# A two-layer gated cross-attention block: new instruction orders and loads, and a bias added in PSUM

### Which function is being tuned?

```python
x = x + tanh(g_xattn[0]) * xattn0(layernorm(x), ctx, ctx)      # 16 heads, 77 keys, D = 256
x = x + tanh(g_ffn[0])   * ffn0(layernorm(x))
x = x + tanh(g_xattn[1]) * xattn1(layernorm(x), ctx)
x = x + tanh(g_ffn[1])   * moe1(layernorm(x))                  # top 1 of 8 experts

def bitlinear(x, w, b):                                        # ffn0
    xq = act_quant(rmsnorm(x))        # 8-bit steps by the row's largest value
    wq = weight_quant(w)              # ternary, by the mean of |w|
    return einsum('bsd,fd->bsf', xq, wq) + b
h = gelu(bitlinear(x, w1, b1), approximate=False)              # F = 1024
return bitlinear(h, w2, b2)
```

### What does the change do?

Four things change. The bias b1 is loaded as two rows, on partitions 0 and 32, and added in PSUM: VectorE computes 1/undo, TensorE turns it into rows, ScalarE copies them to SBUF, and a one-row fp32 product of 1/undo and b1 opens each PSUM group of the first feed-forward product; gelu then reads PSUM with undo as its scale. The loads change: wo0 goes ahead of w1, b1's load is smaller, and the expert weights wait for the first heads. The sums of |w1| move from ScalarE to VectorE. The lists of all engines have new orders, with loads of ScalarE's tables ahead of the first gelu and of the second attention's exponentials; several VectorE steps use scalar_tensor_tensor in place of tensor_scalar.

```diff
-        b1_sb = sb("b1_sb", [P, F])
+        b1_sb = sb("b1_sb", [2 * STRIPE, HALF])
...
             sp.dma_start(wv0_sb[:, :, :].rearrange("p c n -> p (c n)"), wv0).then_inc(s_wv0, 16)
+            sp.dma_start(wo0_sb[:, :, :].rearrange("p c n -> p (c n)"), wo0).then_inc(s_wo0, 16)
...
-            sp.dma_start(wo0_sb[:, :, :].rearrange("p c n -> p (c n)"), wo0).then_inc(s_wo0, 16)
+            for half in range(2):
+                sp.dma_start(b1_sb[half * STRIPE:half * STRIPE + 1, :],
+                             b1[half * HALF:(half + 1) * HALF].rearrange("(a f) -> a f", a=1)).then_inc(s_b1, 16)
...
-            sp.dma_start(b1_sb[:, :], b1.partition_broadcast(P)).then_inc(s_small, 16)
...
+            sp.wait_ge(A0[0].s_headsT, 1)
             for c, done in enumerate((s_ew0, s_ew1)):
                 sp.dma_start(ew[:, c, :, :].rearrange("p e n -> p (e n)"), experts[c]).then_inc(done, 16)
...
+            def undo_turn(f):
+                pe.wait_ge(f.s_undo, 2)
+                pe.transpose(f.banks[2][0:2 * STRIPE, 0:P], f.undo[:, 1:2].to_broadcast([P, 2 * STRIPE]), ident).then_inc(f.s_undo_psum, 1)
+
             def hidden(f):
+                pe.wait_ge(f.s_undo_row, 1)
+                pe.wait_ge(s_b1, 32)
+                for half in range(2):
+                    row = slice(half * STRIPE, half * STRIPE + 1)
+                    pe.matmul(f.banks[1 + half][:, :], f.undo_row[row, :], b1_sb[row, :], start=True, stop=False,
+                              tile_position=(half * STRIPE, 0))
                 pe.wait_ge(f.s_xqT, 1)
...
-                                       start=(k == 0), stop=(k == C - 1))
+                                       start=False, stop=(k == C - 1))
...
             pe.wait_ge(s_consts, 16)
-            keys(0, [banks[1][2 + o][:, 0:KEYS] for o in range(C)])
             query_turn(A0[0])
             keep_warm(1, banks[1][1])
+            keys(0, [banks[1][2 + o][:, 0:KEYS] for o in range(C)])
             query(A0[0])
-            keep_warm(2, banks[1][1])
+            keep_warm(3, banks[1][1])
+            scores(A0[0])
             query_turn(A0[1])
-            keep_warm(1, banks[1][1])
-            scores(A0[0])
-            query(A0[1])
             pe.wait_ge(s_k[0], C)
             values(0, banks[1][3])
+            keep_warm(1, banks[1][1])
+            query(A0[1])
+            max_turn(A0[0])
             scores(A0[1])
-            max_turn(A0[0])
             turned_scores(A0[0])
...
             exp_sums(A0[0])
+            weight_sum(0, banks[0][2][:, D:D + PIECES])
             weigh(A0[0])
             attn_out(A0[0])
-            weight_sum(0, banks[0][0][:, 0:PIECES])
-            weight_sum(1, banks[0][1][:, 0:PIECES])
...
+            ff_turn(FF[0])
+            undo_turn(FF[0])
             pe.wait_ge(s_mean[0], 1)
-            ff_turn(FF[0])
-            pe.wait_ge(s_mean[1], 1)
             hidden(FF[0])
             pe.wait_ge(A0[1].s_x_out, 1)
+            weight_sum(1, banks[1][3][:, D:D + PIECES])
+            ff_turn(FF[1])
+            undo_turn(FF[1])
+            hidden(FF[1])
+            pe.wait_ge(s_mean[1], 1)
             values(1, banks[1][3][:, 0:D])
-            ff_turn(FF[1])
-            hidden(FF[1])
...
             max_turn(A1[0])
+            scores(A1[1])
             turned_scores(A1[0])
-            scores(A1[1])
             max_turn(A1[1])
+            turned_scores(A1[1])
             exp_sums(A1[0])
             weigh(A1[0])
-            turned_scores(A1[1])
             attn_out(A1[0])
...
             def gelu(f, half):
-                act.wait_ge(f.s_hid, half + 1)
+                act.wait_ge(f.s_undo, 1)
+                act.wait_ge(f.s_h_psum, half + 1)
                 at = slice(half * HALF, (half + 1) * HALF)
-                nc.scalar.activation(f.hid[:, at], f.hid[:, at], ACT.Gelu).then_inc(f.s_gel, 1)
+                nc.scalar.activation(f.hid[:, at], f.banks[1 + half][:, :], ACT.Gelu, scale=f.undo[:, 0:1]).then_inc(f.s_gel, 1)
...
             ff_turned(FF[0])
+            undo_turned(FF[0])
+            act.wait_ge(s_fixed, 3)
+            nc.scalar.activation(table[:, 0:1], ones[:, 0:1], ACT.Gelu)
             key_copy()
...
             gelu(FF[1], 1)
+            nc.scalar.activation(table[:, 2:3], ones[:, 0:1], ACT.Exp)
             square(FF[1], 0)
...
-                V.tensor_scalar(a.centred[:, :], a.x_in[:, :], a.mean_var[:, 0:1], a.rstd[:, 0:1],
-                                ALU.subtract, ALU.mult).then_inc(a.s_stats, 1)
+                V.scalar_tensor_tensor(a.centred[:, :], a.x_in[:, :], a.mean_var[:, 0:1],
+                                       a.rstd[:, 0:1].to_broadcast([P, D]), ALU.subtract, ALU.mult).then_inc(a.s_stats, 1)
...
+            def weight_abs(i):
+
+                dve.wait_ge(s_w1, 16)
+                half = PIECES // 2
+                V.tensor_reduce(abs_sum[:, 0, half * i:half * (i + 1)],
+                                w12[:, 0, half * i * PW:half * (i + 1) * PW].rearrange("p (a n) -> p a n", a=half), AX.X,
+                                ALU.add, apply_absolute_value=True).then_inc(s_abs[0], 1)
...
-            def hidden(f, half):
-                dve.wait_ge(f.s_h_psum, half + 1)
...
-                V.scalar_tensor_tensor(f.hid[:, at], f.banks[1 + half][:, :], f.undo[:, 0:1], b1_sb[:, at],
-                                       ALU.mult, ALU.add).then_inc(f.s_hid, 1)
+                dve.wait_ge(f.s_undo, 1)
+                V.reciprocal(f.undo[:, 1:2], f.undo[:, 0:1]).then_inc(f.s_undo, 1)
...
             row_max(A0[1])
+            weight_abs(0)
+            weight_abs(1)
             for o in range(C):
                 sums_inverted(A0[0], o)
             heads(A0[0])
+            weight_mean(0, banks[0][2][:, D:D + PIECES])
             attn_out(A0[0])
-            weight_mean(0, banks[0][0][:, 0:PIECES])
```

More of the change, by code:

```diff
@@ L117, in __init__ @@
         self.undo = sb(n + "undo", [P, 2])
+        self.undo_row = sb(n + "undo_row", [2 * STRIPE, P])
         self.xm = sb(n + "xm", [P, D])
@@ L139, in __init__ @@
         self.s_h_psum = sem(n + "h_psum")
-        self.s_hid = sem(n + "hid_ready")
+        self.s_undo_psum = sem(n + "undo_row_psum")
+        self.s_undo_row = sem(n + "undo_row_ready")
         self.s_gel = sem(n + "gelus_and_squares")
@@ L278, in flamingo_kernel @@
                              "small_loaded"))
-        SMALL = 5 * 16
+        SMALL = 4 * 16
+        s_b1 = sem("b1_loaded")
         s_fixed = sem("fixed_ready")
@@ L450, in weight_sum @@
                 pe.wait_ge(s_fixed, 3)
-                pe.wait_ge(s_abs[n], PIECES)
-                pe.wait_ge(A0[0].s_sums_inv, C)
+                pe.wait_ge(s_abs[n], (2, PIECES)[n])
                 pe.matmul(dst, ones[:, :], abs_sum[:, n, :], start=True, stop=True).then_inc(s_abs_psum[n], 1)
@@ L677, in ff_turned, with undo_turned @@
                 copy(f.xqT[:, :, :].rearrange("p c s -> p (c s)"), f.banks[0][:, 0:D], bias=-MAGIC).then_inc(f.s_xqT, 1)
+            def undo_turned(f):
+                act.wait_ge(f.s_undo_psum, 1)
+                copy(f.undo_row[:, :], f.banks[2][0:2 * STRIPE, 0:P]).then_inc(f.s_undo_row, 1)
             def gate_tanh():
@@ L722, in _ @@
             turned(A0[1])
+            value_copy(0, banks[1][3])
             query(A0[1])
-            value_copy(0, banks[1][3])
             max_turned(A0[0])
@@ L728, in _ @@
             soft(A0[0], 1)
-            weight_abs(0, 0)
+            gate_tanh()
+            weight_abs(1, 0)
             soft(A0[1], 0)
             soft(A0[1], 1)
[L732 to L736, removed]
             weight_abs(1, 1)
             weight_abs(1, 2)
-            weight_abs(1, 3)
             ternary(0, 0)
@@ L743, in _ @@
             ternary(0, 3)
+            weight_abs(1, 3)
             ff_turned(FF[0])
+            undo_turned(FF[0])
+            act.wait_ge(s_fixed, 3)
+            nc.scalar.activation(table[:, 0:1], ones[:, 0:1], ACT.Gelu)
             key_copy()
@@ L749, in _ @@
             gelu(FF[0], 1)
-            value_copy(1, banks[1][3][:, 0:D])
             ff_turned(FF[1])
+            undo_turned(FF[1])
             square(FF[0], 0)
-            expert_high(0)
-            expert_high(1)
             square(FF[0], 1)
@@ L759, in _ @@
             hidden_turned(FF[0])
+            value_copy(1, banks[1][3][:, 0:D])
             gelu(FF[1], 1)
+            nc.scalar.activation(table[:, 2:3], ones[:, 0:1], ACT.Exp)
             square(FF[1], 0)
-            expert_high(2)
-            expert_high(3)
+            expert_high(0)
             square(FF[1], 1)
             hidden_turned(FF[1])
-            expert_high(4)
+            expert_high(1)
             turned(A1[0])
@@ L769, in _ @@
             turned(A1[1])
+            expert_high(2)
             query(A1[1])
             max_turned(A1[0])
-            expert_high(5)
+            expert_high(3)
             soft(A1[0], 0)
@@ L775, in _ @@
             soft(A1[0], 1)
```

(46 more changed lines are left out.)

### What does the profiler show before the change?

One profiled execution on the slowest core, in us unless ns is written; L12 is line 12 of the kernel. 1 busy time (PEld: TensorE's weight loads), 2 busy tenths in 40 slices (PEclk: granted clock), 3 DMA queues, 4 the chain that ended last, 5 costly groups with the idle time before them and its releaser, 6 DMA issues.

```text
span 100.9 us, 1968 instructions; the slowest of 8 cores (94.9 to 100.9 us)
## 1 busy us (share of the span) xinstructions
PE 76.8 (76%) x764; PEld 50.7 (50%) x765; DVE 57.0 (56%) x149; ACT 41.1 (41%) x88; POOL 28.6 (28%) x44
## 2 busy tenths in 40 slices
PE   6996878641799796965956767169995998989970
PEld 2444657531589493413435456168863454634640
DVE  2353335070129755899996660535058838899870
ACT  5011131999405507999923119450430041310510
POOL 0032000000008474837536425500000659500000
PEclk9999999995555555599999999975588599999999
DMA  2999963599896000000000000000000000000012
GB/s 61 184 236 286 341 208 115 139 323 295 181 312 250 16 3 0 0 10 0 0 0 0 0 0 6 0 0 0 6 0 0 0 3 0 0 6 0 0 41 67
DMA packets 2764, 7.79 MB, mean 77 GB/s; under 512 B 698, under 2 KB 1474, under 8 KB 2114
## 3 DMA queue, kind: packets, MB, share of 16 engines
q1 hardware_dynamic: 2610, 7.57, 25.7%
q10 hardware_dynamic: 144, 0.09, 0.5%
HBM read 7.40 MB, written 0.26 MB: 76 GB/s over the span
## 4 chain that ended last, share of the span: by engine, by line
PE 50%; DVE 23%; issue 8%; ACT 7%; DMA 6%; SPq 1%; POOL 1%; DVEq 0%; POOLq 0%; ACTq 0%
PE bank L444 8%; DMA x_in<-x 6%; PE bank L434 6%; PE bank L404 5%; PE bank L422 5%; PE bank L520 4%; PE bank L541 3%; DVE f_hm L925 3%; PE bank L534 3%; PE bank L385 2%; PE bank L370 2%; PE bank L357 2%; ACT a0t_probsT L648 2%; DVE f_hmax L907 2%; DVE a1t_sums_inv L838 2%
## 5 line engine op out<-in xcount | busy, mean ns | idle before, releaser
L541 PE MATMUL bank<-warm 128*64 128x512 bf16 x35 | 12.4, 488 | 0.9 <-DVE minus_half L1010 0.9
L1153 POOL TENSOR_SCALAR w_r<-w,w_inv 128x512 f32<-128x512 f32 x8 | 5.6, 709 | 22.0 <-DVE w_deq L862 20.6
L648 ACT ACTIVATE a0t_probsT<-bank 77x1024 f32<-77x1024 f32 x8 | 7.9, 1015 | 6.6 <-PE bank L410 6.6
L434 PE MATMUL bank<-a0t_probsT,v_blocks 77*32 77x128 f32 x128 | 7.3, 379 | 3.6 <-issue 3.6
L833 DVE TENSOR_REDUCE a0t_row_max<-bank 128x16 f32<-128x1232 f32 x4 | 5.7, 1436 | 7.2 <-PE bank L385 7.2
L1145 POOL TENSOR_TENSOR ew_low<-ew,ew_high 128x512 f16<-128x512 f32 x8 | 9.2, 1166 | 0.3
L434 PEld LDWEIGHTS bank<-a0t_probsT,v_blocks 77*32 77x32 f32 x128 | 5.9, 156 | 4.1 <-issue 3.9
L541 PEld LDWEIGHTS bank<-warm 128*64 128x64 bf16 x35 | 4.1, 135 | 6.8 <-issue 5.0
L667 ACT ACTIVATE w_t<-w_r,minus_magic 128x512 bf16<-128x512 f32 x8 | 5.4, 718 | 5.0 <-POOL w_r L1153 5.0
L1001 DVE SCALAR_TENSOR_TENSOR e_acc<-bank,e_mix_w,e_acc 128x256 f32<-128x256 f32 x14 | 6.5, 479 | 1.2 <-PE bank L534 0.5
L422 PE MATMUL bank<-a0t_probsT,sum_ones 77*32 77x128 f32 x128 | 5.6, 327 | 1.5 <-ACT a0t_probsT L648 1.4
(11 more groups left out here) (164 smaller groups left out, 161.2 us busy)
## 6 DMA issues: line engine op xcount, KB each, us to landing
w<-w SPq DMA_DIRECT2D x2, 1024.0 KB, 10.8
ew<-experts SPq DMA_DIRECT2D x2, 1024.0 KB, 22.8
layer_sb<-layer SPq DMA_DIRECT2D x1, 1024.0 KB, 17.2
b_sb<-b SPq DMA_DIRECT2D x1, 512.0 KB
first<-pack_a SPq DMA_DIRECT2D x1, 333.0 KB, 4.5
x_in<-x SPq DMA_DIRECT2D x2, 128.0 KB, 4.7
wq_sb<-wq SPq DMA_DIRECT2D x1, 256.0 KB, 5.5
wv_sb<-wv SPq DMA_DIRECT2D x1, 256.0 KB, 6.8
```

The lines of the kernel that those rows point to most:

```text
L434: mm = pe.matmul(a.banks[2][cols, o * P:(o + 1) * P], v_blocks[a.layer][:, o * STRIPES + g, j:j + SH, :].rearrange("k a d -> k (a d)"), a. ...
L541: pe.matmul(bank[0:64, :], warm[:, :], warm[:, :].unsqueeze(1).to_broadcast([P, HALF // 64, 64]), start=True, stop=True)
L648: nc.scalar.activation(a.probsT[:, :, o * SH:(o + 1) * SH, :], all_turned[a.t][:, :, o * SH:(o + 1) * SH, :], ACT.Exp).then_inc(a.s_probs, 1)
L1153: G.tensor_scalar(piece(w12_r, n, i), piece(w12, n, i), w_inv[:, n:n + 1], MAGIC, ALU.mult, ALU.add).then_inc(s_round[n], 1)
```

### How fast was the old version?

| | us |
|---|---|
| time before, median of 2 runs | 102.03 (101.59 to 102.48) |
| profiled execution, its own time | 102.73 |
| its span, slowest core (core 0) | 100.9 |
| spans of the 8 cores | 94.9 to 100.9 |
| busy in the span: TensorE / VectorE / ScalarE / GpSimd | 76.8 / 57.0 / 41.1 / 28.6 |
| chain that ended last: TensorE / VectorE / issue / ScalarE / DMA | 50% / 23% / 8% / 7% / 6% |

### What was expected?

The prediction took the kernel as one long chain in which TensorE holds about half of the span. Gains of 2.5 + 1.5 + 0.9 + 0.8 + 2.3 = 8.0 us gave 94.0 us, range 90.0 to 98.5.

### Faster or slower?

Change in run time: +9.9%.

The changed kernel takes 112.28 us (median of 11 runs, 111.61 to 113.08) against 102.43 us (10 runs, 101.36 to 103.64): ratio 1.0993, 95% interval 1.0914 to 1.1071. It is slower by about 10%. The profiled execution took 111.78 us, its spans are 104.6 to 110.0 us. In some executions of either kernel the cores of one die show a lower granted clock and may take longer; ratios with an interval leave these out, while medians and ranges hold all runs.

A forecast was written before the change was run, and what follows sets the result against it.

The forecast's parts named there:

- Feed-forward part: Feed-forward: gelu table load off the chain, about 0.9 us; bias additions swapped for fp32 products and small steps, net 0.8 us.
- The table load: Feed-forward: the 1.28 us load of the gelu table leaves the chain, worth about 0.9 us since part would overlap.
- The price of the bias products: Feed-forward: two 512-column fp32 products side by side take an estimated 1.4 us, partly ahead of the rounded input.
- way to a slower end: Held-back 2 MB meet a later TensorE pause, clock stays 0.50, fp32 products cost twice: 102.5 us; chance of slower 0.04.
- First attention: Value products and the stretch behind: less load traffic takes 2.5 us off TensorE's stop, and fuller clock gives 1.5 us.
- a stop of TensorE: First attention, middle of the value products: 3.63 us stop while DMA engines are full; moving loads away takes off 2.5 us.
- the clock behind it: Thirteen microseconds behind the stop: some of 11.74 us of matmul at clock 0.50 runs at full clock, counted 1.5 us.
- Second attention: Second attention: row maximum leaves the chain and turned scores move to an earlier gap; 2.3 us for both.
- the second tile's row maximum: Second attention: second tile's scores go ahead of first tile's turned scores, so this 1.45 us leaves the chain.
- The turned scores: Second attention: 1.94 us between weighing and output projection moves to an earlier gap; 2.3 us together with the row maximum.
- The new VectorE forms: The new normalisation forms on VectorE were counted as nothing.

### Why was the prediction wrong?

The forecast was 94.0 us, 8 us faster; measured were 112.28 us against 102.43. The main cause is the order of the new lists in the feed-forward part, at two places, and not the bias products. GpSimd has four small root steps there (each turns one number per row into the norm that VectorE needs next, 0.55 us); a pair of steps that prepare expert weights for the last part stands ahead of the first of them, and another pair ahead of the second. With the four root steps moved ahead of both pairs the changed kernel takes 103.71 us; with the sum of |w2| put back where it was, 109.12 us; with both, 100.05 us, which is faster than the kernel before (102.94 us beside it).

- **Feed-forward part, forecast 1.7 us faster, measured 15.5 us slower along the chain. This is the step that failed.** It was priced by the instructions that go and come: a table load and the bias additions on VectorE against a few small steps and the fp32 bias products on TensorE. The positions in the lists were not followed. ScalarE's first expert step moved behind the second tile's gelu, a 1.28 us table load and a square, while GpSimd's list still had its dependents ahead of the root steps that VectorE needs: VectorE waits 4.4 us for one root and 2.1 us for the next, where it waited 0.7 us for each. The product for the mean of |w2| moved behind the first tile's hidden product, and VectorE stands 5.7 us in front of it. The ties that cost here are indirect: VectorE to GpSimd's root, and that through GpSimd's own list to ScalarE's expert step. The Trainium skill says in "Trainium Architecture — The Big Picture", "What this means for kernel authors", that the engines are independent processors, and that a matmul on TensorE doesn't hold up a copy on VectorE unless a semaphore stands between them. The trace agrees as far as these waits go: it puts each of them, 5.7, 4.4 and 2.1 us, down to another engine's step. The table load was no gain either: the load for gelu (1.28 us) left the chain, but the one for the second attention's exponentials came onto it at 55.73 us.
- **The price of the bias products.** The estimate was 1.4 us for a pair side by side. They took 2.08 us for each tile at a granted clock of 0.50, and 1.13 us where the clock was full (first tile, both orders put back). Leaving them out, with b1 missing, saves 3.6 us of the changed kernel. The forecast's way to a slower end, 102.5 us, was that the held-back expert weights meet a later pause of TensorE, the clock stays at half and the products cost twice as much. The weights came between 27 and 35 us, and TensorE was busy for 5.36 of the 6 us from 28 to 34, so that pause was not there; the half clock under the products was. So it named a true cost, but it is the smaller part, and its 102.5 us was 10 us short.
- **First attention, forecast 4.0 us faster (2.5 off a stop of TensorE, 1.5 from the clock behind it), measured 0.8.** The forecast took TensorE's stop to come from the loads, expert weights among them. On the slowest core the stop was 3.63 us before and 5.00 us after; over the cores a stop in these value products took 1.16 to 5.00 us on four of them before and 0.72 to 5.00 us on seven after. So holding the expert weights back did not remove it. After the change the DMA engines' share was 1.02 until 22 us and 0.02 from 23.0 to 24.7 us, and TensorE stood still through both. It is also doubtful that the weights were part of the stop before: when it ended (24.9 us) 5.34 MB had been moved, and 5.21 MB are issued ahead of them, so if the queue moves its loads in the order of issue, an estimate leaves 0.13 MB for them. The half clock behind the stop stayed as well (0.50 from 25 to 38 us on the slowest core).
- **Second attention, forecast 2.3 us faster, measured 4.8.** The forecast had the second tile's row maximum leave the chain, and the turned scores leave the gap behind the weighing. The first did not happen: the 1.45 us row maximum is on the chain before (63.15 us) and after (76.24 us). The scores ahead of it did come sooner: from the second tile's statistics to the row maximum it takes 5.66 us in place of 7.28. The turned scores, 1.94 us behind the weighing before, are 1.11 us ahead of the sums after. Part of the rest is the clock, which the forecast did not count on here: it was 1.00 in that part after the change, where it had been 0.66 from 66 to 80 us, and an output projection took 1.10 us in place of 2.00. What raised it no run shows, so this surplus is luck.
- **The new VectorE forms (scalar_tensor_tensor or tensor_tensor in place of tensor_scalar).** The forecast counted those of the normalisation as nothing and had no term for the same change in the routing, where each row's expert is picked. There it cost some 2 us for the first tile, see below; no run tried that alone.

### What carries over to other kernels?

When engines run fixed lists, price a new order by walking each list: for every step that another engine waits for, ask which step stands ahead of it and when that one's own input comes. Put small steps that feed the chain ahead of large ones that have time, and when a producer is moved on one engine, move its dependents on the others too. A trace shows such a place as one engine's wait on a tiny instruction whose input has long been there.

### What did the runs show of the hardware that was not expected?

**TensorE's stop goes with the arrival of a packet of an instruction queue.** After the change the stop is long on cores 0, 2, 3, 4 and 6 (2.64 to 5.00 us), short on cores 1 and 7 (0.72 and 0.89 us) and not there on core 5. On the first five the one packet of queue q8 between 16 and 25 us falls behind 19.5 us, while TensorE stands still; cores 1, 5 and 7 have one ahead of 19.5 us. On each of the seven cores with a stop TensorE goes on 1.3 to 1.5 us after that packet has landed, and the stops of the kernel before in the same products end 1.2 to 1.6 us after theirs. DMA queues of core 0 from 19.5 to 25 us, and of core 1 from 16 to 19.5 us (packets, MB, share):

```profile
q8 instruction: 1, 0.02, 1.0%
```

```profile
q8 instruction: 1, 0.02, 1.7%
```

That a late load of TensorE's instructions is the cause is the likely reading; the profile does not name the engine of q8, and what makes the packet late was not tried. The Trainium skill ("Runtime: NRT & Kernel Launch", "Instruction fetch mechanics") has the refill in 16 KiB blocks and calls its cost mostly hidden. The packet of 0.02 MB fits that size; a stop of 5.00 us, if it is this, is not hidden.

**VectorE steps with two SBUF inputs end with GpSimd's step.** Four lines of the timeline after, from the routing, core 0:

```profile
93.48 3.38 POOL L1165 TENSOR_TENSOR ew_low<-ew,ew_high 128x512 f16<-128x512 f32 x3
...
93.71 0.94 DVE L1007 TENSOR_TENSOR e_weight<-e_weight,gates 128x1 f32<-128x1 f32 x1
94.69 1.08 DVE L1009 SCALAR_TENSOR_TENSOR e_mix<-e_tie,e_tmax,e_weight 128x8 f32<-128x8 f32 x1
95.80 1.07 DVE L1012 SCALAR_TENSOR_TENSOR e_mix_w<-e_mix,ones 128x8 f32<-128x8 f32 x1
```

Each of the three VectorE steps ends within 0.03 us of one of the three GpSimd steps that the first line adds up to 3.38 us. Before, as tensor_scalar beside the same GpSimd work, they took less:

```profile
83.86 3.43 POOL L1145 TENSOR_TENSOR ew_low<-ew,ew_high 128x512 f16<-128x512 f32 x3
...
86.50 0.21 DVE L985 TENSOR_SCALAR e_weight<-e_weight,gates 128x1 f32<-128x1 f32 x1
...
86.75 0.56 DVE L987 TENSOR_SCALAR e_mix<-e_tie,e_tmax,e_weight 128x8 f32<-128x8 f32 x1
...
87.35 0.17 DVE L990 TENSOR_SCALAR e_mix_w<-e_mix 128x8 f32<-128x8 f32 x1
```

That is 3.09 against 0.94 us, on the chain in both. The old forms are not free of it either: `e_mix` ends at 87.31 us, with GpSimd's steps (87.29 us); only `e_weight` ran beside them at its usual length, and `e_mix_w` came after them. The Trainium skill ("SBUF — State Buffer", "SBUF: two separate sides") says that a VectorE step with two SBUF inputs and a GpSimd step that reads SBUF lock each other out of a shared pair of ports for a whole instruction. The trace agrees for the new forms, which took 0.94, 1.08 and 1.07 us beside GpSimd steps of about 1.15 us.
